# A graph kernel: lists put in order behind the neighbours' sum, tiles 3 and 4 selected in front of the second division, tile 1's maxima in four pieces

**Profile.** One profiled execution on the slowest core, in us unless ns is written; L12 is line 12 of the kernel. 1 busy time (PEld: TensorE's weight loads), 2 busy tenths in 40 slices (PEclk: granted clock), 3 DMA queues, 4 the chain that ended last, 5 costly groups with the idle time before them and its releaser, 6 DMA issues.

```text
span 1708.1 us, 20637 instructions
## 1 busy us (share of the span) xinstructions
PE 1038.7 (61%) x6130; PEld 679.8 (40%) x6146; DVE 1255.3 (73%) x3552; ACT 683.2 (40%) x1119; POOL 1080.1 (63%) x1057
## 2 busy tenths in 40 slices
PE   0030274676826876476946687477837786668777
PEld 0020142553416443453426343363426443544373
DVE  7988676985969776996869856996869653844472
ACT  1020042544624453435525444344525453534543
POOL 3777777756777477765777477774777477760000
PEclk9999987788968888688968788688868888788889
DMA  5263431316213442325312262314412151112000
GB/s 185 95 202 95 112 120 50 89 46 212 83 52 83 131 156 58 87 51 170 124 50 83 88 200 57 88 44 155 145 50 59 47 172 46 49 47 87 0 1 13
DMA packets 95587, 157.26 MB, mean 92 GB/s; under 512 B 20342, under 2 KB 62332, under 8 KB 95372
## 3 DMA queue, kind: packets, MB, share of 16 engines
q1 hardware_dynamic: 62060, 88.62, 15.5%
q0 software_dynamic: 33312, 66.45, 15.1%
HBM read 142.41 MB, written 12.58 MB: 91 GB/s over the span
## 4 chain that ended last, share of the span: by engine, by line
POOL 31%; DVE 29%; issue 17%; PE 13%; ACT 5%; DMA 3%; POOLq 1%; DVEq 0%; ACTq 0%; SPq 0%
POOL gath L424 30%; PE psA L1232 5%; DVE score L940 4%; DVE found L843 2%; DVE stats L744 2%; DVE top L841 2%; DVE best L909 2%; DMA gath<-h_rows,order 2%; DVE tmp L920 2%; PE psA L1300 2%; ACT hn L588 1%; DVE found L826 1%; PE psC L1379 1%; DVE hcT L920 1%; PE psB L1197 1%
## 5 line engine op out<-in xcount | busy, mean ns | idle before, releaser
L424 POOL DMA_INDIRECT gath<-h_rows,order x913 | 943.6, 1033 | 365.9 <-issue 275.4
L909 DVE TENSOR_REDUCE best<-gath 128x128 f32<-128x3200 f32 (+7 forms) x64 | 208.2, 3261 | 185.9 <-DMA gath<-h_rows,order 184.3
L1197 PE MATMUL psB<-ident,hn 128*128 128x128 f32 x192 | 53.3, 434 | 310.5 <-ACT hn L588 287.7
L549 ACT ACTIVATE prob<-score,negmax 128x1024 f32<-128x1024 f32 x128 | 147.1, 1149 | 140.7 <-DVE negmax L940 83.9
L588 ACT ACTIVATE hn<-xs,shift,root 128x128 f32<-128x128 f32 x168 | 66.9, 480 | 300.2 <-DVE shift L757 300.2
L1232 PE MATMUL psA<-mask,score 128*128 128x512 bf16 x752 | 167.5, 383 | 1.5 <-issue 0.7
L1197 PEld LDWEIGHTS psB<-ident,hn 128*128 128x128 f32 x192 | 34.4, 217 | 324.6 <-ACT hn L588 300.3
L1347 PE MATMUL psB<-prob,gz 128*128 128x512 f32 x256 | 127.4, 627 | 21.8 <-ACT gz L559 21.8
L1300 PE MATMUL psA<-gn,probT 128*128 128x128 f32 x1024 | 133.0, 288 | 0.0
L1300 PEld LDWEIGHTS psA<-gn,probT 128*128 128x128 f32 x1024 | 127.6, 204 | 0.8
L1232 PEld LDWEIGHTS psA<-mask,score 128*128 128x128 bf16 x768 | 76.5, 100 | 102.5 <-issue 15.5
(11 more groups left out here) (179 smaller groups left out, 2282.8 us busy)
## 6 DMA issues: line engine op xcount, KB each, us to landing
raw<-in_adj_dram SPq DMA_DIRECT2D x64, 512.0 KB, 3.9
kraw<-in_adj_dram SPq DMA_DIRECT2D x64, 512.0 KB, 5.7
gath<-h_rows,order POOLq DMA_INDIRECT x977, 2.5
h<-in_x_dram SPq DMA_DIRECT2D x8, 512.0 KB, 8.4
h_rows<-h SPq DMA_DIRECT2D x8, 512.0 KB, 3.6
xs<-in_x_dram SPq DMA_DIRECT2D x8, 512.0 KB, 4.6
hn<-agg_rows SPq DMA_DIRECT2D x8, 512.0 KB, 7.6
out_dram<-xs SPq DMA_DIRECT2D x8, 512.0 KB, 3.5
```

Of the source, the lines that this page charges most:

```text
L424: return nc.gpsimd.indirect_dma_start(out=dst[0:parts], out_offset=None, in_=h0_rows[q][:, :], in_offset=bass.IndirectOffsetOnAxis(ap=orde ...
L549: nc.scalar.activation(prob[:, t % 2, :], score[:, t % 2, :], ACT.Exp, bias=negmax[:, t:t + 1], scale=-1.0, accum_out=total[:, t:t + 1]).t ...
L909: V.tensor_reduce(out=best[:, t, :], in_=rows.rearrange("p (s c) -> p c s", c=C), axis=AX_X, op=ALU.max).then_inc(reduced, 1)
L1197: last = nc.tensor.transpose(dst[:, t * P:(t + 1) * P], src[:, t * P:(t + 1) * P], ident[:, :])
```

**Starting point.**

| what | value |
|---|---|
| time, median of 3 runs | 1703.1 us (1701.65 to 1708.33) |
| profiled execution, its own time / its span | 1710.71 us / 1708.1 us |
| busy share of the span | VectorE (DVE) 73%, GpSimd (POOL) 63%, TensorE (PE) 61%, ScalarE (ACT) 40% |
| chain that ended last, by engine | POOL 31%, DVE 29%, issue 17%, PE 13%, ACT 5%, DMA 3% |
| L424, the gathers on POOL, x913 | 943.6 us busy, mean 1033 ns; 365.9 us idle before them, 275.4 of it issue |
| L909, the maxima on DVE, x64 | 208.2 us busy; 185.9 us idle before them, 184.3 of it ended by a gather |
| L798 and L800, passes of the selection on DVE | mean 414 ns and 407 ns |
| L998, the division on DVE, x32 | 21.9 us busy; 93.4 us idle before it, 93.3 of it ended by PE L1232 |

**Reference program.**

```python
h = relu(layernorm(x))
vals, idx = top_k(where(adj != 0, -arange(N), -inf), 25)   # first 25 neighbours
agg = where(valid, h[idx], -inf).max(axis=2)               # layer 0
x = x + relu(concat([h, agg]) @ W0 + b0)
h = relu(layernorm(x))
x = x + elu(softmax(masked(leaky(s1 + s2), adj), axis=1) @ (h @ W1))   # layer 1, first attention
h = relu(layernorm(x))
x = x + softmax(masked(leaky(s1 + s2), adj), axis=-1) @ (h @ W2)       # layer 2, second attention
h = relu(layernorm(x))
def conv(h, root, rel, b):                                  # layer 3, mask = (adj == 1)
    return h @ root + b + ((mask.T @ h) / max(mask.sum(0), 1)) @ rel
x = x + elu(conv(elu(conv(h, ...)), ...))
```

**Patch.** On TensorE, `sort_lists` moves from behind the second matmul of the first convolution to in front of it, right behind the neighbours' sum; it now waits for the copied reciprocal degrees (`ideg_sb`), as they lie in the same PSUM bank. On VectorE, `list_nodes` moves from behind `split(g, 1)` to behind `divide(g, 0)`. The selection of tiles 3 and 4 moves from the first attention of the next graph to in front of `divide(g, 1)`; the loads of the adjacency rows move with it. In the first attention three passes of the selection stand behind each tile in place of six, and behind each of its last four tiles a quarter of tile 1's maxima, which stood behind the attention.

```diff
--- before.py
+++ after.py
@@ -341,7 +341,8 @@
             for t in range(4):
                 load_adj(2, t)
             load_agg(0, first=True)
-            load_adj(2, 4)
+            for t in range(4, 7):
+                load_adj(2, t)
 
             def iteration(g, q, left=4):
                 if left >= 1:
@@ -352,19 +353,24 @@
                     sp.sem_inc(sp_turn, 1)
                     load_x0(g + 2, q)
                 if left >= 2:
-                    for t in range(5, T):
-                        load_adj(g + 2, t)
+                    load_adj(g + 2, T - 1)
                 if left >= 2:
                     store_h0(g + 2, q)
                 if left >= 3:
-                    for t in range(5):
+                    for t in range(4):
                         load_adj(g + 3, t)
                 if left >= 1:
                     for t in range(3, 6):
                         load_kinds(g + 1, t)
+                if left >= 3:
+                    load_adj(g + 3, 4)
+                if left >= 1:
                     load_agg(g + 1)
                     for t in range(6, T):
                         load_kinds(g + 1, t)
+                if left >= 3:
+                    load_adj(g + 3, 5)
+                    load_adj(g + 3, 6)
                 sp.wait_ge(x_final, g + 2)
                 sp.sem_inc(sp_turn, 1)
                 sp.dma_start(out_v[g], xs[q][:, :, :]).then_inc(out_stored, 16)
@@ -909,6 +915,19 @@
                 V.tensor_reduce(out=best[:, t, :], in_=rows.rearrange("p (s c) -> p c s", c=C),
                                 axis=AX_X, op=ALU.max).then_inc(reduced, 1)
 
+            def reduce_piece(g, t, piece, pieces):
+
+                cut = slice(piece * C // pieces, (piece + 1) * C // pieces)
+                rows = gath[:, FIRST[t] * C:(FIRST[t] + SLOTS[t]) * C]
+                if piece == 0:
+                    dve.wait_ge(gathered[t], rows_of(g, t))
+                    dve.sem_inc(dve_turn, 1)
+                    dve.wait_ge(rest_done, 7 * g + t)
+                last = V.tensor_reduce(out=best[:, t, cut], in_=rows.rearrange("p (s c) -> p c s", c=C)[:, cut, :],
+                                       axis=AX_X, op=ALU.max)
+                if piece == pieces - 1:
+                    last.then_inc(reduced, 1)
+
             def head(g, q):
                 dve.wait_ge(x0_in, 16 * g + 16)
                 moments((1, h0[q])).then_inc(norm0_ready, 1)
@@ -941,15 +960,17 @@
                                            scale=1.0, scalar=3e38, op0=ALU.add, op1=ALU.min,
                                            accum_out=negmax[:, t:t + 1]).then_inc(score_ready, 1)
 
-            def attention1(g, q, ahead):
-
-
-                along = [(first + i % 2, i // 2) for first in (3, 5) for i in range(2 * PASSES)]
+            def attention1(g, q, ahead, following):
+
+
+                along = [(5 + i % 2, i // 2) for i in range(2 * PASSES)]
                 for t in range(T):
                     masked(g, 0, t)
                     if ahead:
-                        for tile, n in along[6 * t:6 * t + 6]:
+                        for tile, n in along[3 * t:3 * t + 3]:
                             select_pass(g + 2, q, tile, n)
+                    if following and t >= T - 4:
+                        reduce_piece(g + 1, 1, t - (T - 4), 4)
                     if t + 1 < T:
                         invert_sum(g, t)
 
@@ -1033,11 +1054,10 @@
                 if left >= 1:
                     reduce(g + 1, 0)
 
-                attention1(g, q, left >= 2)
+                attention1(g, q, left >= 2, left >= 1)
                 V.tensor_scalar(flat(mask[:, :, :]), flat(kinds[:, :, :]), 0.0, BIG, ALU.is_equal, ALU.mult).then_inc(mask_ready, 1)
                 invert_sum(g, T - 1)
                 if left >= 1:
-                    reduce(g + 1, 1)
                     reduce(g + 1, 2)
                 above = []
                 for h in range(2):
@@ -1093,16 +1113,17 @@
                 if left >= 3:
                     select(g + 3, o, (0,), range(0, 7))
                 divide(g, 0)
+                if left >= 2:
+                    list_nodes(g + 2, q)
                 if left >= 3:
                     select(g + 3, o, (0,), range(7, PASSES))
                 elu(g, 0)
                 if left >= 3:
                     select(g + 3, o, (1, 2), range(0, 5))
                 split(g, 1)
-                if left >= 2:
-                    list_nodes(g + 2, q)
                 if left >= 3:
                     select(g + 3, o, (1, 2), range(5, PASSES))
+                    select(g + 3, o, (3, 4))
                 divide(g, 1)
                 elu(g, 1)
                 for h in range(2):
@@ -1158,13 +1179,15 @@
             mark(place(1), onehot0)
             reduce(0, 4, first=True)
             list_nodes(1, 1)
+            select(2, 0, (0, 1), range(0, 5))
             for t in range(5, T):
                 reduce(0, t, first=True)
             for t, s in HALVED.items():
                 V.memset(gath[P // 2:P, (FIRST[t] + s) * C:(FIRST[t] + SLOTS[t]) * C], 0.0)
-            select(2, 0, (0, 1))
+            select(2, 0, (0, 1), range(5, PASSES))
             join_eight()
-            select(2, 0, (2,))
+            select(2, 0, (2, 3))
+            select(2, 0, (4,))
             settle_links()
             with dve.Fori(0, (B - 4) // 2) as pair:
                 for q in range(2):
@@ -1241,11 +1264,13 @@
                 pe.wait_ge(part_sb, 12 * g + 6 * n + 6)
                 for h in range(2):
                     neighbours(h, 2, range(T)).then_inc(neigh_ps, 1)
+                if lists is not None:
+
+                    pe.wait_ge(ideg_sb, g + 1)
+                    sort_lists(*lists)
                 for h in range(2):
                     pe.wait_ge(neighT_sb, 4 * g + 2 * n + h + 1)
                     nc.tensor.matmul(psD[:, COLS[h]], conv_w[:, 2 * n + 1, :], aggT[:, COLS[h]], start=False, stop=True).then_inc(conv_ps, 1)
-                if lists is not None:
-                    sort_lists(*lists)
                 if following:
                     nodes_again(g + 1)
                     turn_maxima(g + 1)
```

**Effect.** The kernel now needs 2.9% less time.

The changed kernel took 1657.53 us (median of 4 runs, 1652.79 to 1659.55), the kernel before 1705.71 us beside it: a ratio of 0.9714, 95% interval 0.9679 to 0.9749, or 48 us saved. The profiled execution took 1652.79 us with a span of 1650.7 us; it is the fastest of the four, while that of the kernel before (1710.71 us) lies above its median, so the traces show a larger step, 57.4 us of span.

What follows compares the result with a forecast made beforehand. The loop of list, some 92 us of gathers, tile 2's maxima, second attention and list was taken to set the period. Six lists 9.5 us sooner give 57 us, less a few us of start-up: 1649 us, between 1636 and 1672.

Steps and rivals of the forecast that it cites:

- The loop that sets the period: GpSimd and VectorE: list, some 92 us of gathers, tile 2's maxima, second attention, next list set the period of a graph.
- The second convolution also starts sooner: TensorE: the second convolution, which waits for the list, may start sooner too; no size given.
- The sum of 6 x 9.5 = 57 us: GpSimd's waits for the list: each of six lists lets it start 9.5 us sooner, 57 us in all.
- the list could be written near 965: VectorE: after the sum's end at 962.7, the 1.75 us sort and the first division's end at 963.4, list near 965.
- The second division some 7 us later: VectorE: 24 passes, 10 us, mostly fit the 8.60 us gap, but tile 4's rows arrive late; division some 7 us later.
- VectorE should still reach tile 2's maxima ahead of the gathers, with less of the 14.83 us left, and the full gain should stand: VectorE at tile 2's maxima: added work stays beside the loop, some of the 14.83 us wait remains, full gain kept.
- The pieces of tile 1's maxima paid for by fewer passes in the first attention: VectorE, first attention: dropping 24 passes gives back what the four pieces cost, 5.67 us for a tile of that size.
- The way to a slower kernel: VectorE, second division: late tile 4 rows carry some 30 us into the next graph; 1733 us, chance of slower 0.04.
- Start-up: Ahead of the first graph: selecting two more tiles there takes a few us off the gain.

**Why the prediction was right, and where it was a little off.**

The main cause: the period of a graph was a loop of list, some 92 us of gathers, maxima of tile 2, second attention, next list, and the change makes each list about 10 us sooner. GpSimd's wait for six lists fell from 89.5 to 30.3 us, and the period of a graph in the middle of the run from 194.2 to 184.4 us. With the lists moved alone, selection and maxima left where they were, the kernel took 1649.1 us against 1704.3, a ratio of 0.9671 (0.9654 to 0.9689), the whole gain; with selection and maxima moved and the lists left late it took 1706.8 us, a ratio of 1.0012 (0.9998 to 1.0025), no gain.

Point by point:

- The loop that sets the period, read from a 15.29 us wait of GpSimd for the list and a 14.83 us wait of VectorE for tile 2's gathers: right. From the first gather to tile 2's maxima it is 92.6 us after and 92.0 us before; from there to the next list it is 90.5 us after and 100.9 us before. The second convolution also starts sooner, but that is not the cause, as VectorE still waits 6.5 to 10.2 us for tile 2's gathers in each of the five graphs in the middle when the lists alone are moved.
- The sum of 6 x 9.5 = 57 us: right. The waits fell by 59.2 us, 9.9 us a list, and the lists moved alone saved 55 us.
- That the list could be written near 965 because the sort would end by then and VectorE be done with the first division: right. Counted from the start of the neighbours' sum the list came 12.2 us behind, which is 964.5 on the clock of the kernel before. It was the place of VectorE's instruction that mattered most; with that alone moved the kernel took 1659.2 us, 45 of the 55 us.
- The second division some 7 us later, as tile 4's rows arrive late: the size came out, 34.0 us behind the first division after 26.4 us, but by luck. The prediction laid the 10 us of the 24 passes of tiles 3 and 4 into the 8.60 us that VectorE stood still ahead of this division. That gap was made by the late list and goes when the list moves: with the lists moved alone the second division came 19.2 us behind the first, with 0.79 us of waiting. Measured from there the passes cost 8.7 us (27.9 us, with the rows there in time) and the wait for the rows some 6 us more, 14.8 us in all; the 7 us that the moved list gave back are why only 7.6 us show.
- That this would stay hidden, "VectorE should still reach tile 2's maxima ahead of the gathers, with less of the 14.83 us left, and the full gain should stand": this is the step that was off. The slack that it counted on was that of the kernel before. Ahead of tile 2's maxima VectorE waited, in the five graphs in the middle, 13.4 to 15.3 us before, 6.5 to 10.2 us with the lists moved alone, 5.2 to 9.2 us with the full change but tile 4's rows loaded ahead of three other loads, and 0 to 3.0 us with the full change, none in two of the five in its first trace. In these two, behind the lists at 562.54 and 1118.92 us, the chain of waits runs through tile 4's transfer and the second division, and the periods are 187.3 and 186.4 us instead of some 184. The full change took 1657.5 and 1656.9 us on two occasions; without the move of the selection it took 1650.0 us, and with that move but the rows loaded sooner 1650.3 us. So the forecast of 1649 us was the time of the gathers' loop alone, and some 6 to 8 us were missing for a second path that had become as long; the intervals of the ratios (0.9688 to 0.9735 for the full change, 0.9667 to 0.9711 with the rows sooner) overlap, so that size is rough.
- The pieces of tile 1's maxima paid for by fewer passes in the first attention: right in effect. With the lists and the pieces, the selection left in place, the kernel took 1650.0 us, that of the lists alone (1649.1 us). With the lists alone VectorE already had slack, so the room that the fewer passes make was not needed for the time.
- The way to a slower kernel, tile 4's rows holding VectorE so long that both waits for gathers are used up: the mechanism was the right one to name and did show, but small. The rows held VectorE 5.3 to 7.0 us in a graph and not some 30 us, and this cost some 6 to 8 us in the whole run, where the forecast for that way had the gain gone and 5 us lost in each of six graphs.
- Start-up: the list of the first loop came at 378.38 us after and 379.36 us with the lists alone, so the selection of two more tiles ahead of the first graph, for which the forecast took off a few us, cost nothing that can be seen (380.26 us in the second trace of the full change).

**What to carry to other kernels.**

When the engine that carries the loop waits for a small instruction on a busy engine, look for the place in that engine's program where its input is already there: here moving one instruction of 0.37 us was worth 45 us, since it lies in a loop that runs six times. Before filling an idle gap with other work, ask whether the change itself closes that gap, as it did here with the 8.60 us, and when that work's data arrive and what they queue behind. And when a loop is shortened, measure the next longest path by the slack in the trace, 14.83 us here, less what the shorter loop takes of it (10.19 us were left with the lists alone) and less everything that the same change puts on that path.

**What the hardware showed that was not expected.**

A gather of 128 rows keeps GpSimd 0.94 us as a rule, but 2.80 us where it meets VectorE's mask instruction. The timeline after, VectorE and then GpSimd:

```profile
981.92 2.28 DVE L1053 TENSOR_SCALAR mask<-kinds 128x8192 bf16<-128x8192 bf16 x1
...
980.98 0.94 POOL L430 DMA_INDIRECT gath<-h_rows,order  x1 [0.30 <-issue]
982.22 2.80 POOL L430 DMA_INDIRECT gath<-h_rows,order  x1 [0.30 <-issue]
985.33 0.95 POOL L430 DMA_INDIRECT gath<-h_rows,order  x1 [0.30 <-issue]
```

The gather that starts at 982.22, 0.3 us into the mask instruction, ends at 985.02, 0.8 us behind its end at 984.20; the neighbours on either side are of the usual length. Of the 24 mask instructions of this trace 21 run beside gathers, and each of the 21 overlaps one gather of 2.47 to 3.03 us; of all the other gathers a single one, at the start, took more than 2.1 us. The Trainium skill, in "SBUF — State Buffer", section "SBUF: two separate sides", says that VectorE in some modes shuts GpSimd out of a port pair that the two share, so that descriptors of a DMA issued from GpSimd wait; by that rule the gather should last until the VectorE instruction has ended, and the trace agrees, with 2.80 us against 0.94 us. No run here took the mask instruction away.

A load of 512 KB lands in 4.8 us in the median of the adjacency loads after, but tile 4's took 7.04 us in the graph whose period was 187.3 us, issued right behind three more loads of that size on the same queue. The Trainium skill, in "DMA: Bandwidth & Descriptors", section "Issuing engines are not separate DMA queues", says that transfers of all issuing engines run on the same 16 DMA engines and interleave. That bears on it, since the gathers issued from GpSimd run in the same stretch; no run here tells the share of the gathers from that of the loads ahead.
